# Matmuls of zeros ahead of the first block's score jobs in a fused attention and expert kernel

**Profiler page.** The page is one execution under the profiler, slowest core; times in us unless marked ns, Lnnn a source line. Parts: engine busy times, 40 slices in busy tenths (PEclk is TensorE's granted clock), DMA queues, the critical chain, the costliest instruction groups (busy, mean ns, idle before and its releaser), DMA issues.

```text
span 591.3 us, 10274 instructions
## 1 busy us (share of the span) xinstructions
PE 526.3 (89%) x3241; PEld 243.1 (41%) x3241; DVE 462.7 (78%) x1125; ACT 351.5 (59%) x803; POOL 141.5 (24%) x218
## 2 busy tenths in 40 slices
PE   5659889999999998999999999999998999998880
PEld 3324444434434343443334334434334335654460
DVE  3667898989999899898988989889854425777673
ACT  2104757576577666677676876777787884331450
POOL 9801220202111111020101002002013156224744
PEclk9755998999999999999999999999999899999995
DMA  6655000480100380100000000000001012221233
GB/s 152 140 139 97 4 3 0 130 135 12 29 1 29 84 143 20 31 0 29 2 0 29 2 2 27 1 2 2 0 3 37 21 35 57 44 58 32 49 65 93
DMA packets 21748, 25.70 MB, mean 43 GB/s; under 512 B 2992, under 2 KB 18104, under 8 KB 21176
## 3 DMA queue, kind: packets, MB, share of 16 engines
q1 hardware_dynamic: 19728, 21.77, 16.1%
q0 software_dynamic: 1536, 3.15, 3.1%
q10 hardware_dynamic: 432, 0.13, 0.1%
HBM read 16.39 MB, written 8.26 MB: 42 GB/s over the span
## 4 chain that ended last, share of the span: by engine, by line
PE 58%; DVE 12%; DMA 9%; ACT 9%; issue 5%; SPq 3%; POOL 3%; POOLq 0%; ACTq 0%; DVEq 0%
PE out_ps L1296 20%; PE ring_ps L1279 16%; PE score_ps L1258 9%; ACT probs L860 7%; DMA q_stack<-max_rows 4%; DVE part_max L982 4%; DVE score_ps L989 3%; PE score_ps L1385 3%; DMA k_stack<-parts_dram 2%; SPq L603 1%; PE ring_ps L1402 1%; PE ring_ps L1305 1%; POOL after_k L805 1%; PE ring_ps L1266 1%; PE score_ps L1337 1%
## 5 line engine op out<-in xcount | busy, mean ns | idle before, releaser
L860 ACT ACTIVATE probs<-ring_ps 128x512 f32<-128x512 f32 (+3 forms) x611 | 280.5, 541 | 129.7 <-PE ring_ps L1279 128.1
L982 DVE TENSOR_REDUCE part_max<-score_ps 128x2 f32<-128x1024 f32 x192 | 227.3, 1221 | 25.6 <-PE score_ps L1258 24.5
L1279 PE MATMUL ring_ps<-q_stack,k_stack 64*128 64x512 f32 (+3 forms) x611 | 183.1, 422 | 16.9 <-ACT probs L860 13.5
L1258 PE MATMUL score_ps<-k_stack,q_stack 64*128 64x512 f32 (+3 forms) x640 | 152.9, 431 | 13.5 <-DVE part_max L989 6.3
L1296 PE MATMUL out_ps<-probs,v_aug 128*32 128x512 f32 (+3 forms) x1280 | 154.0, 553 | 2.9 <-POOL probs L731 2.1
L1279 PEld LDWEIGHTS ring_ps<-q_stack,k_stack 64*128 64x128 f32 x611 | 88.1, 189 | 121.1 <-ACT probs L860 102.7
L989 DVE CUSTOM_DVE_ANT_0 score_ps<-score_ps,mask_qk 128x128 f32<-128x128 f32 (+3 forms) x256 | 118.8, 519 | 16.4 <-PE score_ps L1258 15.9
L1258 PEld LDWEIGHTS score_ps<-k_stack,q_stack 64*128 64x128 f32 x640 | 73.4, 193 | 84.6 <-DVE part_max L989 33.4
L731 POOL TENSOR_SCALAR_AFFINE_SELECT probs<-probs 128x512 f32<-128x512 f32 x64 | 40.8, 637 | 165.6 <-ACT probs L860 165.3
L1296 PEld LDWEIGHTS out_ps<-probs,v_aug 128*32 128x32 f32 x1280 | 25.5, 109 | 39.1 <-issue 16.3
L792 POOL DMA_INDIRECT qk_parts<-xs_dram,after_q x30 | 30.6, 1022 | 27.1 <-DVE after_q L1121 19.2
(11 more groups left out here) (175 smaller groups left out, 408.6 us busy)
## 6 DMA issues: line engine op xcount, KB each, us to landing
parts_dram<-qk_parts SPq DMA_DIRECT2D x16, 256.0 KB, 3.5
q_stack<-parts_dram SPq DMA_DIRECT2D x12, 256.0 KB
k_stack<-parts_dram SPq DMA_DIRECT2D x6, 512.0 KB, 13.9
sorted_dram<-after_q SPq DMA_DIRECT2D x30, 64.0 KB, 1.5
x_sb<-in_L_attn_x_dram SPq DMA_DIRECT2D x4, 256.0 KB, 5.9
q_stack<-max_rows SPq DMA_DIRECT2D x64, 4.0 KB
w_gu<-n_L_ffn_expert_gate_dram SPq DMA_DIRECT2D x8, 128.0 KB, 2.2
w_gu<-in_L_ffn_expert_up_dram SPq DMA_DIRECT2D x8, 128.0 KB, 2.4
```

The lines of the kernel that those rows point to most:

```text
L860: act.activation(probs[:, n % RING, 0:w], bank(it)[:, 0:w], ACT.Exp, scale=SCALE).then_inc(probs_ready, 1)
L982: dve.tensor_reduce(out=part_max[:, s % 2, t, 2 * hp:2 * hp + 2, c], in_=score_ps[:, m % 2, :, 0:w], axis=AX.X, op=ALU.max).then_inc(score ...
L1258: last = mm(score_ps[:, m % 2, i, 0:w], q_stack[rows, B % 2, 2 * g + hp, t * P:(t + 1) * P], k_stack[rows, c, 2 * g + hp, 0:w], start=True ...
L1279: mm(bank(it)[:, 0:w], k_stack[rows, j // TPB, u, j % TPB * P:(j % TPB + 1) * P], q_stack[rows, B % 2, u, skip:BLK], start=True, stop=True ...
```

**Starting point.**

- median of 3 runs: 594.84 us (593.65 to 599.2)
- the profiled execution: 593.51 us, span 591.3 us
- TensorE matmuls busy: 526.3 us, 89%
- VectorE busy: 462.7 us, 78%
- ScalarE busy: 351.5 us, 59%
- mean granted TensorE clock: 0.952 of full speed

**Computes.**

```python
q = proj(Wq, bq); k = proj(Wk, bk); v = proj(Wv, bv)      # (1, 16, 2048, 8)
scores = einsum('bhqd,bhkd->bhqk', q, k) / sqrt(8)         # causal mask: -inf above the diagonal
p = softmax(scores - max(scores))
x = layernorm(x + einsum('bhqk,bhkd->bhqd', p, v) @ Wo.T + bo)
# x -> experts: argmax of x @ router_w.T, scaled by its sigmoid,
#      silu(x @ gate[e]) * (x @ up[e]) @ down[e], plus a shared expert
x = layernorm(x + moe_out + shared)
```

**Modification.** Ten matmuls of bfloat16 zeros are put ahead of the wait for the first stacks (job 0), fourteen ahead of the wait for the rest (job 8), and two ahead of each of the 32 score jobs of the first block, behind its waits. Each has 128 rows and 512 columns; the weights are the first 128 columns of the mask tile, which are zero, and the columns are the whole mask tile. They write into the half of `score_ps` that the job's own matmuls then overwrite. TensorE now waits for the mask tile as well before its first instruction.

```diff
+WARMING = {(0, 0): 2, (0, 1): 2, (0, 2): 2, (0, 3): 2}
+WARMING_WAITS = {0: 10, 8: 14}
...
-            pe.wait_ge(pool_step, 3)
+            pe.wait_ge(pool_step, 4)
             pe.wait_ge(qk_loaded, 32)
...
                     elif m == 1:
                         pe.wait_ge(w_kept, 4)
+                    if m in WARMING_WAITS:
+                        for i in range(WARMING_WAITS[m]):
+                            mm(score_ps[:, m % 2, i % 2, :], mask_qk[:, 0:P], mask_qk[:, :], start=True, stop=True)
                     if B == 0 and g == 0 and t == 0:
                         pe.wait_ge(first_k_stacked, K_STACKED)
                         pe.wait_ge(first_q_stacked, Q_STACKED)
                     elif g == (1 if B == 0 else 0) and t == 0:
                         pe.wait_ge(k_stacked[c], K_STACKED)
                         pe.wait_ge(q_stacked[B], Q_STACKED + (CLEARED if B >= 2 else 0))
+                    for i in range(WARMING.get((B, g), 0)):
+                        mm(score_ps[:, m % 2, i % 2, :], mask_qk[:, 0:P], mask_qk[:, :], start=True, stop=True)
                     for i in range(2):
                         rows = slice(HALF * i, HALF * (i + 1))
```

**Outcome.** Run time went up by 0.8%.

The changed kernel is slower: a median of 600.58 us (596.82 to 605.87, 42 runs) against 597.15 us (590.73 to 602.82, 42 runs) for the kernel before on the same chips, ratio 1.008 with a 95% interval of [1.006, 1.010]. The ratio is taken chip by chip, so it is not quite that of the two medians (1.006); 0.8% is 4.8 us. The profiled execution took 598.74 us, span 596.5 us, 5.2 us more than before.

A forecast was written before the change was run, and what follows sets the result against it. In the first block VectorE and the transfers were taken to set the pace until about 43 us, TensorE afterwards. Delay of 2.5 to 4 us less 1 to 2 us recovery gave about 2 us longer: 597 us, between 592.5 and 602.

The forecast's parts named there:

- Job 0 late by 1.6 us: First score job: twelve zeros take about 2.5 us from 19.9 us, so it starts near 22.5 instead of 20.90.
- The first maxima at about 32.5 us: First step's maxima, copied at 30.76 us before, move with the late first score job to about 32.5 us.
- Job 8 at 36 to 37.5 us: Fourteen zeros behind the first maxima, 2.8 to 4.5 us, start job 8 2.5 to 4 us after its former 33.64.
- Zeros at 0.2 us each: Each 512-column matmul of zeros costs about 0.2 us at full clock, 0.4 at half; 48 in jobs 8 to 31: 9.6 us.
- One to two us of recovery: Behind job 8 in the first block, a faster clock wins back 1 to 2 us of the 2.5 to 4 us delay.
- 7 us of gain at full clock against 5.6 us of zeros in the dense part: Some 14 us of dense half-clock TensorE work shrinks by about 7 us, nearly paying for about 28 zeros there.
- The transfer of the second step's maxima as a limit: Placement of these maxima ends at 58.1 us by a long-queued transfer whose predecessors now start later, limiting recovery.
- Nothing is removed behind 60 us: The change acts in the first 60 us, the first block; after that nothing is removed.
- The loss case's sum: Clock stays at half: 48 zeros at 0.4 us, less 3 us of former idling, atop a late job 8: about 612 us.

**Why the prediction came out as it did.**

The prediction said 597 us, about 2 us more than before, in a range of 592.5 to 602; 600.58 us was measured, a ratio of 1.008 or 4.8 us. The direction held, as did the account of job 8; the recovery that was to follow it did not come, so that the loss is 4.8 us and not about 2.

**The main cause.** The changed kernel's delay is 5.0 us at the fourth step's maxima, 70 us in, and stays there to the end (5.2 us). Of it, 3.0 us lie ahead of job 8, which starts at 36.63 us instead of 33.64, and 2.0 us between job 8 and the fourth step's maxima, a stretch of 33.44 us instead of 31.47. The first part is carried on: with twenty more zeros ahead of job 8 it started 4.46 us later still, and the fourth step's maxima came 4.46 us later. The second part is what the pairs of zeros cost above what the clock gives back: with sixteen more pairs in jobs 16 to 31, at the same, full clock, the stretch grew by 6.5 us, without the sixteen pairs of these jobs it shrank to 29.84 us and the kernel ran at 0.9995 [0.9949, 1.0042] of the time before, and with those sixteen alone it was at 1.0050 [1.0018, 1.0083].

**Job 0 late by 1.6 us: too much.** It was 0.5 us late. The prediction took TensorE to come free at 19.9 us, from the profile before, where the preparation ran at half speed (8 small matmuls in 2.08 us from 11.5 us). In the profile after they took 1.16 us, the ten zeros ran from 16.39 to 18.71 us, and TensorE then waited 2.17 us for the transfer of k. That earlier full clock lies ahead of the first zero. Whether it is chance or has to do with TensorE's added wait for the mask tile is not settled: all seven traces with that wait show the eight matmuls at 1.16 us, and there is one trace without it; TensorE's first instruction starts upon the same transfer in both, at 4.24 us after and 4.36 us before. The ten zeros cost nothing, as they ended inside the wait; only the pair behind the wait delayed the job.

**The first maxima at about 32.5 us: right in sum, wrong in its parts.** They were copied at 32.34 us. The step from job 0 to this copy took 10.92 us instead of 9.86: the pairs lengthened it by 1.1 us at full clock, which the prediction had at nothing, and that made up for the job 0 that was less late. With only the pairs, and the clock at half in this step, it took 12.8 us.

**Job 8 at 36 to 37.5 us: right.** It started at 36.63 us. The fourteen zeros took 4.18 us from 32.10 us, the first of them at half clock, and no wait was left when they ended at 36.11 us. They were meant to fill the wait for the transfer that had released the job at 33.64 us before, 2.91 us long there. But they stand behind the transposes of the first step's maxima, for which TensorE first idles 2.64 us, and these came late themselves, so that only 1.5 us were left from 32.10 to 33.64 us for 4.0 us of zeros.

**Zeros at 0.2 us each: right for a row of them, low for pairs.** Twenty more in a row took 4.23 us, 0.21 us each. The Trainium skill, in "TensorE: Matmul & The Clock Gate", section "Wait — 56ns, not 53.3ns?", gives 215.7 ns from start to start for 512 columns at the full clock; the trace agrees. A pair between score jobs, however, occupied TensorE for 0.53 us (54.89 to 55.42 us), 0.27 us a zero, so the forty-eight behind job 8 took about 13 us rather than 9.6. Not all of that reached the end: with sixteen pairs more in jobs 16 to 31 each zero lengthened the stretch by 0.20 us, and between the third and the fourth step's maxima, at full clock, the first two zeros of a job cost about 0.11 us each and the next two 0.22 us.

**One to two us of recovery: the step that failed.** The prediction set 7 us of gain at full clock against 5.6 us of zeros in the dense part and expected the stretch behind job 8 to become 1 to 2 us shorter. It became 2.0 us longer. The clock nearly did what was expected of it, full from 34.1 us on where it had been at half up to 56.5 us, but the count of zeros was low twice: it took 28 of the 48, and each at 0.2 us instead of 0.27. The other twenty lie in the part where VectorE had set the pace, and there they are not free either. From job 8 to the second step's maxima the kernel took 13.51 us instead of 12.22, in spite of the full clock, and these 1.3 us, which the prediction had at nothing, are the larger part of the 2.0; in the dense part behind, up to the fourth step's maxima, it took 19.93 us instead of 19.25, where the prediction had a gain. The likely reason, argued from the order of the instructions, is that a zero stands behind the job's wait for its half of the score tile, and so lies between VectorE's release and the scores that VectorE needs next.

**The transfer of the second step's maxima as a limit: it was none after.** The prediction held that it would end later than 58.1 us and keep TensorE waiting. In the changed kernel TensorE reached those matmuls at 62.66 us without a wait for a transfer, and was busy for all of the 4 us from 62 to 66 us. The pairs had made TensorE the later of the two: without the pairs of jobs 16 to 31, TensorE waited again, up to 63.62 us, for this transfer. So a full clock alone could not have recovered all that the prediction's 7 us suggest; the transfer stood behind it as the next limit.

**Nothing is removed behind 60 us: right.** The distance of the two traces is 4.96 us at 65 to 70 us and 4.95 us at 84 to 89 us.

**The loss case's sum.** Its terms, 48 zeros at 0.4 us less 3 us on top of 594.84 us, give 611 us, and with a job 8 that is 2.5 to 4 us late 613.5 to 615, not 612. The case did not arise in the profile.

**What stays open.** How much of the loss in the average execution belongs to each part: the clock in the first 60 us takes another course from one execution to the next. Two kernels that differ from the changed one only from job 16 on had it at half from 22 us, where the changed kernel had it full. The profiles show the pairs of jobs 16 to 31 costing between 3.6 us (their removal, clock partly at half) and 7.3 us (they alone, mostly at half clock). A kernel with a full clock and no zeros at all behind job 8 was not to be had, so the worth of the clock by itself was not measured in full. Nor was it shown that a late job 8 is carried in full where no pairs stand behind it.

**What to carry to other kernels.**

Work that only keeps the clock up was free here in one place alone: wholly inside a wait that something else ends. The ten zeros ahead of job 0 ended 2.17 us before the transfer landed and delayed nothing; the fourteen ahead of job 8 were longer than what was left of their wait and delayed the job. Behind a wait, or between the jobs of an engine that the next stage stands waiting for, such work is paid for in part or nearly in full (here 0.11 to 0.22 of 0.27 us each), and the faster clock must save more than that in the same stretch. Before adding it, work out the stretch at full clock and ask what sets the pace then: a pair of 512 columns takes 0.43 us instead of 0.80, and behind TensorE stood VectorE in one part and a transfer in the other.

**What the runs showed of the hardware.**

A TensorE that was busy nearly all the time did not always get the full clock. With the pairs left out, it was busy for 23.75 of the 24 us from 46 to 70 us and stayed at half clock (granted 0.50 in both windows). Pairs of zeros in each job were no safeguard either: in the run without the pairs of jobs 16 to 31, TensorE was busy for all of the 8 us from 22 to 30 us, a pair of zeros in each job, at a granted 0.50. With fourteen zeros in a row from 32.10 us the changed kernel's clock was full again about 2 us later, and with a pair in each job it stayed full to 95 us; with the pairs left out, the same row from 30.65 us had it full after about 4 us. In the kernel before it came back at 56.5 us with real work alone. The Trainium skill, in "TensorE: Matmul & The Clock Gate", section "What you observe", tells of a clock that rises under sustained matmul activity; that agrees with the rows of zeros and not with the 24 us of real work, and the measurement decides. What made the difference was not tried.
